# Folding a norm into attention scores, a plain 32-bit last product, and a tail stage moved into the expert loop

### What is the reference?

```python
x = x + focused_linear_attention(layernorm(x), ctx)
x = x + experts(layernorm(x))       # h = x@W1.T ; (val * silu(gate)) @ W2.T ; weighted by the router
# L1 attention
query = layernorm(x) @ Wq
key, value = split(ctx @ Wkv)
scores = einsum('bqd,bkd->bqk', query, key) / sqrt(128)
x = x + einsum('bqk,bkd->bqd', softmax(scores), value)
# L1 feed-forward; W1 is (512, 128), W2 is (128, 512), both made ternary (-1, 0, 1)
h = gelu(layernorm(x) @ ternary(W1).T + b1)
x = x + h @ ternary(W2).T + b2
```

### What was edited?

Third norm: the mean is taken out of the query weights (`wq1_centre`, once at the start), so that the raw residual is transposed (`x2_T`) and multiplied; the rows' reciprocal deviation enters as the scale of the exponential, with the bias minus maximum times that deviation. The scores' constant factor is applied when the folded keys are copied. The exponential is issued once per tile. The first half's third norm, softmax, product with the values and fourth norm sums are all placed in the expert loop, with two changes of ScalarE's function table there, and its fourth norm is applied by VectorE. The two ternary weight passes come two and three chunks later. Behind the loop there are no dummy products. The last down product is one plain 32-bit product for each block, and two of the first half's four stand before the second half's up products.

```diff
-TAIL_WARM = [9, 3, 2, 7, 3]
+LN1_ORDER = [(0, 0), (0, 1), (1, 0), (2, 0), (1, 1), (2, 1)]
...
-            def ff_round(h, c):
-                pool.wait_ge(gelu_ready, FF1_CHUNKS * h + c + 1)
-                nc.gpsimd.tensor_scalar(gelu_hi[h][c][:, :], gelu[h][c][:, :], 1.0, 0.0, ALU.mult, ALU.add).then_inc(gelu_hi_ready, 1)
...
+                nc.scalar.activation(wq_k1T[:, :], val_ps[0][:, 0:B * CTX], ACT.Copy,
+                                     scale=float(1.0 / np.sqrt(C))).then_inc(wqk_ready, 1)
...
-                nc.scalar.activation(s_exp[h][:, t0:t1, :], s_shift[h][:, t0:t1, :], ACT.Exp,
-                                     scale=float(1.0 / np.sqrt(C))).then_inc(s_exp_ready, 1)
+                for t in range(t0, t1):
+                    last = nc.scalar.activation(s_exp[h][:, t, :], part_ps[k][:, (t - t0) * CTX:(t - t0 + 1) * CTX], ACT.Exp,
+                                                bias=s_shift[h][:, t:t + 1], scale=ln_rstd[ln1(k, 0)][:, t:t + 1])
+                last.then_inc(s_exp_ready, 1)
...
-                if n == 24:
+                if n == 20:
                     xn3_columns(0)
+                if n == 23:
+                    nc.scalar.preload_act_table_set("exp_and_others")
+                    softmax_exp(0)
+                    nc.scalar.preload_act_table_set("silu_and_others")
+                if n == 26:
+                    read_probsT(0)
             nc.scalar.preload_act_table_set("exp_and_others")
-            softmax_exp(0)
-            read_probsT(0)
-            for k in (1, 2):
-                xn3_columns(k)
+            xn3_columns(1)
+            xn4_columns(0)
+            xn3_columns(2)
             for k in (1, 2):
                 softmax_exp(k)
             for k in (1, 2):
                 read_probsT(k)
-            normalise(x3[0], ln1(0, 1))
-            xn4_columns(0)
             nc.scalar.preload_act_table_set("gelu_and_others")
-            ff_gelu(0, 0)
-            xn4_columns(1)
-            xn4_columns(2)
-            for c in range(1, FF1_CHUNKS):
+            for c in range(3):
                 ff_gelu(0, c)
+            for k in (1, 2):
+                xn4_columns(k)
+            ff_gelu(0, 3)
...
+            def wq1_centre():
+
+                dve.wait_ge(rest_in, 16)
+                link(nc.vector.bn_stats(wq1_stats[:, :], packed("Wq1T")))
+                link(nc.vector.bn_aggr(wq1_mv[:, :], wq1_stats[:, :]))
+                nc.vector.tensor_scalar(wq1_flat[:, :], packed("Wq1T"), wq1_mv[:, 0:1], None,
+                                        ALU.subtract).then_inc(wq1_ready, 1)
...
-                nc.vector.tensor_tensor(s_shift[h][:, t0:t1, :], sc,
-                                        s_max[h][:, t0:t1].unsqueeze(2).broadcast_to([P, t1 - t0, CTX]),
-                                        ALU.subtract).then_inc(s_shift_ready, 1)
+                dve.wait_ge(rstd_ready, ln1(k, 0) + 1)
+                nc.vector.scalar_tensor_tensor(out=s_shift[h][:, t0:t1], in0=s_max[h][:, t0:t1], scalar=-1.0,
+                                               in1=ln_rstd[ln1(k, 0)][:, t0:t1], op0=ALU.mult,
+                                               op1=ALU.mult).then_inc(s_shift_ready, 1)
...
-                if n == 17:
+                if n == 18:
+                    x2_sums(0)
+                if n == 19:
+                    ln_var_sum(ln1(0, 0))
+                if n == 20:
                     ternary(0)
-                if n == 18:
+                if n == 21:
                     ternary(1)
-                if n == 19:
-                    x2_sums(0)
-                if n == 20:
-                    ln_var_sum(ln1(0, 0))
                 if n == 22:
-                    ln_end(x2[0], ln1(0, 0))
-                if n == 26:
                     softmax_shift(0)
-            softmax_sum(0)
-            add_expert(B * EXPERTS - 1)
+                if n == 24:
+                    softmax_sum(0)
+                if n == 28:
+                    add_att1(0)
+                if n == 29:
+                    ln_sums(x3[0], ln1(0, 1))
+                if n == 30:
+                    ln_var_sum(ln1(0, 1))
+            ln_end(x3[0], ln1(0, 1))
+            add_expert(B * EXPERTS - 2)
...
+            add_expert(B * EXPERTS - 1, range(A0, A1))
             x2_sums(A)
             ln_var_sum(ln1(A, 0), A0, A1)
+            add_expert(B * EXPERTS - 1, range(Z0, Z1))
             x2_sums(Z)
             ln_var_sum(ln1(Z, 0), Z0, Z1)
-            ln_end(x2[1], ln1(A, 0), A0, A1)
-            ln_end(x2[1], ln1(Z, 0), Z0, Z1)
-            add_att1(0)
             softmax_shift(A)
+            xn4_rest(0)
             softmax_shift(Z)
...
-            for c in range(FF1_CHUNKS):
-                ff_rest(0, c)
-            ff_rest(1, 0)
...
+            def x2_T(k):
+
+                h, t0, t1 = PARTS[k]
+                pe.wait_ge(x2_added, TILES * (EXPERTS * (h + 1) - 1) + t1)
+                for t in range(t0, t1):
+                    last = nc.tensor.transpose(part_turn_ps[k][:, (t - t0) * P:(t - t0 + 1) * P], x2[h][:, t, :], ident)
+                last.then_inc(lnT_ps_ready, 1)
...
-                pe.wait_ge(gelu_lo_ready, FF1_CHUNKS * h + c + 1)
-                w = tern[:, 1, c * P:(c + 1) * P]
-                nc.tensor.matmul(y_ps[h][:, :], w, gelu_lo[h][c][:, :], start=False, stop=False, skip_group_check=True)
-                nc.tensor.matmul(y_ps[h][:, :], w, gelu_hi[h][c][:, :], start=False, stop=(c == FF1_CHUNKS - 1),
-                                 skip_group_check=True).then_inc(ff_done, 1)
+                pe.wait_ge(gelu_ready, FF1_CHUNKS * h + c + 1)
+                nc.tensor.matmul(y_ps[h][:, :], tern[:, 1, c * P:(c + 1) * P].bitcast(f32), gelu[h][c][:, :], start=False,
+                                 stop=(c == FF1_CHUNKS - 1), skip_group_check=True).then_inc(ff_done, 1)
...
-                if n == 23:
+                if n == 19:
                     pe.wait_ge(logits_read, 2)
-                    ln_T(side1, ln1(0, 0))
+                    x2_T(0)
+                if n == 21:
+                    pe.wait_ge(scale_read, 1)
+                    scores(0)
                 if n == 25:
-                    pe.wait_ge(abs_ps_ready, 1)
-                    scores(0)
+                    probs_turn(0)
+                if n == 27:
+                    att1_products(0)
             expert_down(B * EXPERTS - 1)
-            probs_turn(0)
-            att1_products(0)
-            pe.wait_ge(silu_ready, B * CHUNKS)
-            keep_warm(gate_ps[0], TAIL_WARM[0])
-            for k in (1, 2):
-                ln_T(part_turn_ps[k], ln1(k, 0), *PARTS[k][1:])
+            pe.wait_ge(gated_ready, B * CHUNKS)
+            x2_T(1)
+            ln_T(side0, ln1(0, 1))
+            x2_T(2)
             for k in (1, 2):
                 scores(k)
             residual_T(0)
-            keep_warm(gate_ps[0], TAIL_WARM[1])
             for k in (1, 2):
                 probs_turn(k)
-            keep_warm(gate_ps[0], TAIL_WARM[2])
             for k in (1, 2):
                 att1_products(k)
-            keep_warm(gate_ps[0], TAIL_WARM[3])
-            ln_T(side0, ln1(0, 1))
-            keep_warm(gate_ps[0], TAIL_WARM[4])
             ff_up_hi()
             ff_up_lo()
-            for k in (1, 2):
-                ln_T(part_ps[k], ln1(k, 1), *PARTS[k][1:])
+            ff_down(0, 0)
+            ln_T(part_ps[1], ln1(1, 1), *PARTS[1][1:])
+            ff_down(0, 1)
+            ln_T(part_ps[2], ln1(2, 1), *PARTS[2][1:])
             residual_T(1)
             ff_up_last()
-            for h in range(B):
-                for c in range(FF1_CHUNKS):
-                    ff_down(h, c)
+            for c in (2, 3):
+                ff_down(0, c)
+            for c in range(FF1_CHUNKS):
+                ff_down(1, c)
```

More of the change, by code:

```diff
@@ L129, in build @@
         k1T = sb("k1T", [P, B * CTX])
+        wq1_stats = sb("wq1_stats", [P, 6])
+        wq1_mv = sb("wq1_mv", [P, 2])
+        wq1_flat = sb("wq1_flat", [P, C])
         wq_k1T = sb("wq_k1T", [P, B * CTX])
@@ L137, in build @@
         ln_var = [sb(f"ln_var_{i}", [P, TILES]) for i in LN]
-        ln_shift = sb("ln_shift", [P, TILES])
         ln_rstd = [sb(f"ln_rstd_{i}", [P, TILES]) for i in LN]
         ln_out_ring = [sb(f"ln_out_{h}", [P, TILES, C]) for h in range(B)]
-        ln_out = [ln_out_ring[h] for h, _t0, _t1 in PARTS0 + PARTS0 + PARTS + PARTS]
+        ln_out = [ln_out_ring[h] for h, _t0, _t1 in PARTS0 + PARTS0 + [PARTS[k] for k, _which in LN1_ORDER]]
         xn1T = per_half("xn1T", [P, N_TOK])
@@ L169, in build @@
         s_max = per_half("s_max", [P, TILES])
-        s_shift = [sb("s_shift", [P, TILES, CTX])] * B
+        s_shift = per_half("s_shift", [P, TILES])
         s_exp = per_half("s_exp", [P, TILES, CTX])
@@ L183, in build @@
         gated = [sb(f"gated_{i}", [P, N_TOK]) for i in range(SW)]
[L184 to L187, removed]
```

(65 more changed lines are left out.)

### What does the profiler show before the change?

One profiled execution on the slowest core, in us unless ns is written; L12 is line 12 of the kernel. 1 busy time (PEld: TensorE's weight loads), 2 busy tenths in 40 slices (PEclk: granted clock), 3 DMA queues, 4 the chain that ended last, 5 costly groups with the idle time before them and its releaser, 6 DMA issues.

```text
span 131.8 us, 2230 instructions
## 1 busy us (share of the span) xinstructions
PE 121.4 (92%) x746; PEld 104.2 (79%) x746; DVE 92.3 (70%) x322; ACT 53.2 (40%) x110; POOL 31.2 (24%) x40
## 2 busy tenths in 40 slices
PE   7998997999999959999999999999999699999780
PEld 6387976989889849898899889899889589977330
DVE  0858789484669947578659977636754987887990
ACT  3559353764423502427222311512317113679402
POOL 1435813312420093000000030000000040347940
PEclk9999999999999999999999999999999999999997
DMA  4998210123000000000000000000000000000004
GB/s 139 292 357 317 70 52 0 30 95 107 12 5 2 0 0 0 2 5 0 0 0 0 0 5 0 0 0 2 0 5 0 0 0 0 0 5 0 0 0 159
DMA packets 3468, 5.48 MB, mean 42 GB/s; under 512 B 385, under 2 KB 1665, under 8 KB 3458
## 3 DMA queue, kind: packets, MB, share of 16 engines
q1 hardware_dynamic: 3456, 5.34, 12.4%
q10 hardware_dynamic: 2, 0.00, 0.0%
HBM read 4.82 MB, written 0.52 MB: 41 GB/s over the span
## 4 chain that ended last, share of the span: by engine, by line
PE 73%; DVE 9%; ACT 5%; DMA 4%; issue 3%; POOL 2%; SPq 1%; ACTq 0%; DVEq 0%
PE expert_ps L1071 21%; PE gate_ps L1036 6%; PE val_ps L1036 6%; PE gate_ps L1039 6%; PE gate_ps L1037 6%; PE val_ps L1039 6%; PE val_ps L1037 6%; DMA w_raw<-w 4%; DVE first_lo L810 2%; DVE last_lo L810 2%; PE gate_ps L931 2%; PE val_ps L931 1%; ACT ln_out L485 1%; PE side L924 1%; DVE ln_stats L581 1%
## 5 line engine op out<-in xcount | busy, mean ns | idle before, releaser
L463 ACT ACTIVATE silu_g<-gate_ps 128x512 f32<-128x512 f32 x32 | 19.1, 598 | 46.6 <-PE gate_ps L1039 41.9
L1071 PEld LDWEIGHTS expert_ps<-w_sb,gated 128*128 128x128 f32 x256 | 30.9, 191 | 1.8 <-DVE x L746 0.6
L1071 PE MATMUL expert_ps<-w_sb,gated 128*128 128x128 f32 x256 | 31.2, 275 | 0.4 <-DVE x L746 0.4
L735 DVE TENSOR_TENSOR gated<-val_ps,silu_g 128x512 f32<-128x512 f32 x32 | 22.0, 689 | 11.0 <-PE val_ps L1039 10.6
L314 POOL TENSOR_TENSOR ln_rstd<-ln_var,neg_half_power 128x2 f32<-128x2 f32 (+1 forms) x12 | 10.2, 853 | 78.9 <-DVE ln_var L588 78.8
L746 DVE SCALAR_TENSOR_TENSOR x<-expert_ps,route,x 128x128 f32<-128x128 f32 x56 | 15.9, 344 | 11.2 <-PE expert_ps L1071 7.5
L1036 PE MATMUL gate_ps<-xn_hi,w_lo 128*128 128x512 f32 x32 | 13.9, 436 | 1.4 <-issue 1.4
L1036 PE MATMUL val_ps<-xn_hi,w_lo 128*128 128x512 f32 x32 | 12.6, 394 | 0.0
L1039 PE MATMUL gate_ps<-xn_lo,w_hi 128*128 128x512 f32 x32 | 12.6, 393 | 0.0
L1037 PE MATMUL gate_ps<-xn_hi,w_hi 128*128 128x512 f32 x32 | 12.6, 392 | 0.0
L1039 PE MATMUL val_ps<-xn_lo,w_hi 128*128 128x512 f32 x32 | 12.5, 392 | 0.0
(11 more groups left out here) (208 smaller groups left out, 191.9 us busy)
## 6 DMA issues: line engine op xcount, KB each, us to landing
w_raw<-w SPq DMA_DIRECT2D x8, 256.0 KB, 4.3
w_sb<-w SPq DMA_DIRECT2D x8, 128.0 KB, 4.2
x_in<-x SPq DMA_DIRECT2D x2, 256.0 KB, 3.3
tw_raw<-ternary_w SPq DMA_DIRECT2D x1, 512.0 KB, 5.7
small<-pack SPq DMA_DIRECT2D x1, 334.0 KB, 3.1
small<-pack SPq DMA_DIRECT2D x1, 274.5 KB, 4.9
out<-q_six SPq DMA_DIRECT2D x1, 256.0 KB, 2.0
out<-q_six SPq DMA_DIRECT2D x2, 128.0 KB, 2.0
```

Source lines behind the costliest of these rows:

```text
L463: nc.scalar.activation(silu_g[n % SG][:, :], gate_ps[n % 2][:, :], ACT.Silu).then_inc(silu_ready, 1)
L735: nc.vector.tensor_tensor(gated[n % SW][:, :], val_ps[n % 2][:, :], silu_g[n % SG][:, :], ALU.mult).then_inc(gated_ready, 1)
L1071: last = nc.tensor.matmul(expert_bank(g, t)[:, t * P:(t + 1) * P], gated[(CHUNKS_PER_EXPERT * g + c) % SW][:, t * P:(t + 1) * P], w2_sb[:, ...
```

### How long did it take before?

| | |
|---|---|
| time, median of 3 | 133.89 us (133.86 to 134.92) |
| the profiled execution's own time | 133.61 us |
| its span in the profile | 131.8 us |
| TensorE products, busy | 121.4 us (92%) |
| TensorE weight loads, busy | 104.2 us (79%) |
| VectorE busy | 92.3 us (70%) |
| ScalarE busy | 53.2 us (40%) |
| GpSimd busy | 31.2 us (24%) |
| mean granted TensorE clock | 0.993 |

### What did the forecast say?

The prediction took TensorE to bound the expert loop and a chain passing between engines, none of them full, to set the end behind it. Its terms, +1.3 - 4.5 - 1.7 = -4.9 us, gave 129.0 us, range 127.7 to 131.8 us.

### Did it help?

Change in run time: -2.7%.

The kernel takes 130.28 us after the change (median; 130.07 to 132.14) beside 133.94 us before: the ratio is 0.9726, 95% interval 0.9692 to 0.9760. It is 3.66 us faster.

The account below looks back on a forecast made before the run.

Parts of the forecast that it names:

- The loop: Expert loop: the first half's turn and product with the values move in and lengthen it, +1.3 us; ScalarE and VectorE additions count nothing.
- The second half's attention: Behind the expert loop: work leaves the chain, not all of it comes back; second half's normalised rows ready 4.5 us earlier.
- three things off the chain: Behind the expert loop: two moved products, 2.01 us of dummy products, ScalarE's 1.66 us first-half normalisation; together 5.3 us removed.
- The last stage: Last down product: six plain 32-bit blocks remain behind the up products, 5.4 us against about 7 us before; 1.7 us gained.
- The clock: Behind the expert loop without dummies: granted clock expected to hold, being 1.00 where TensorE was busy 2.78 of 4 us.
- The way to the other side: Behind the expert loop: granted clock falls to 1.2 GHz, time about 139 us; slower by over 1% given 0.08.
- The price of 11 us: Path behind the expert loop: products take twice as long if the granted clock falls to 1.2 GHz, some 11 us more.

### Why was the prediction right, and which terms were off?

**The outcome.** 129.0 us (127.7 to 131.8) was forecast and 130.28 us measured, 3.66 us faster than before instead of 4.9 us. The main cause is the move of the first half's exponential, turn, product with the values, row sums and fourth norm into the expert loop. With everything but this move in place, and the granted clock held by ten dummy products, the kernel took 132.72 us, a ratio to the kernel before of 0.9920; with the move the ratio is 0.9726. The move is thus worth 2.0 to 2.6 us of the 3.66 us (the lower figure is an estimate and allows for 0.6 us that the order of VectorE's work in that run may have cost). In the traces it adds 1.3 us to the loop, and takes 3.87 us off the stretch from the loop's end to the last product. The rest, about 1.0 us or more, belongs to the folded third norm, the down products that go ahead and the fewer dummies: without the move they take 1.62 us off that stretch (28.97 to 27.35 us), and longer passes in the loop take 0.65 us back. No run parted these. The plain down product alone gained nothing (ratio 1.0022), nor did leaving out the dummies alone (1.0106) or both together (1.0036).

**The loop: +1.3 us predicted, +1.93 us measured.** The forecast counted the two moved products, and they cost what it said (0.44 + 0.89 = 1.33 us). ScalarE's two table loads and VectorE's extra work, which it counted as nothing in the loop, didn't hold up the passes. What it had no term for: a pass of the up products took 395 ns instead of 392 ns in the mean, 192 passes, 0.6 us. With an unused tile that puts the operands that stream through TensorE back to where they lay before, modulo 2048 bytes, the passes took 392 ns, the loop was 0.63 us shorter, and 1.30 us more than before was left.

**The second half's attention: -4.5 us predicted, -3.92 us measured**, from the start of the last but one expert's down product to the second half's fourth norm. The forecast took three things off the chain, with ScalarE's 1.66 us for the first half's fourth norm among them, and counted nothing for VectorE, which "had idle time". On average VectorE is idle in the loop, but this norm falls on the loop's last chunks, where the chain passes to VectorE: it waits for GpSimd's reciprocal deviation (1.02 us), applies the norm in 1.12 us, and only then adds the last but one expert, for which TensorE waits 1.05 us (0.4 us before). Adding the expert first cut TensorE's wait to 0.4 us but made the stretch to the last product 0.32 us longer, while VectorE sat idle 0.30 us longer. So no single wait of TensorE costs there; the rows point to VectorE's amount of work (busy for 3.83 of the 4 us from 104 us on). That this is the missing 0.58 us is a reading of the rows: no run took work off VectorE there.

**The last stage: -1.7 us predicted, -1.57 us measured.** The products themselves gave less than the forecast: six plain blocks behind the up products took 5.17 us (5.4 us forecast), where the eight split ones had taken 6.49 us (about 7 us in the forecast; 5.4 from 7 is 1.6, not 1.7). That is 1.32 us. The other 0.25 us came ahead of them, between the second half's fourth norm and the end of its up products, for which the forecast had no term, so that the sum came so close is in part luck. The forecast tied the gain to the two blocks that go ahead, and that is what counts: the kernel before with a plain product and all eight blocks behind the up products took 134.03 us, ratio 1.0022, with 6.88 us for the eight. The Trainium skill (FP8 and Floating Point Precision, TensorE Precision Notes) has true 32-bit products in four passes; the trace's 0.86 us for a plain product, 3.7 times the 0.23 us of one pass, is near that.

**The clock.** The forecast let the clock hold because TensorE was busy for 2.78 of 4 us in one stretch at full clock. It held at 1.00 from the loop to the last product in the profiled execution; one of the four executions had a mean of 0.974, and where its clock fell isn't known. The reason was weak: such a stretch doesn't tell that the dummies can be left out. In the kernel before, with nothing changed but the dummies left out, TensorE was busy for 2.41 of the 4 us from 104 us on, the granted clock then fell (0.57 in the mean of the next 4 us), and the kernel took 135.44 us, ratio 1.0106. After the change it was busy for 2.69 us of the same 4 us and for 3.45 us of the next, and the clock held. The way to the other side that the forecast named, a fall of the clock, was thus real for the kernel before. With the move undone and no dummies the ratio was 1.0068, and the clock was 0.50 from 116 to 122 us; there TensorE had also waited 1.34 us for VectorE, and the run with ten dummies mended both, so the move's own part in holding the clock isn't shown. The price of 11 us for a fall was too high (and 129.0 and 11 make 140, not 139): the run without dummies lost 1.7 us, and in its profiled execution the clock came back within 4 us both times. The Trainium skill (TensorE: Matmul & The Clock Gate, What's actually happening) says that a clock gate passes half or all of the clock's pulses, by how busy TensorE has been recently; the two levels agree with that run, 0.50 from 110 to 112 us and 1.00 from 112 to 114 us.

### What carries over to other kernels?

Work of one half that waits on several engines in turn can pay when it goes into another stage that one engine bounds: here it cost 1.3 us there and took 3.9 us off the tail. Trading split products for plain ones gained nothing by itself, as TensorE then needed 6.88 us where the helpers had taken 6.49 us. With two of the eight blocks multiplied earlier, while TensorE would have waited, the six left took 5.17 us; whether split blocks could go ahead as well, no run shows. Try the removal of dummies together with what fills the pauses: alone it made this kernel 1.1% slower, and after the whole change the clock held without them.

### What did the hardware show that I had not expected?

The place of the operands in on-chip memory changed the length of TensorE's passes: 395 ns in the mean with the tiles as the change left them, 392 ns with 1504 unused bytes ahead of them, at the same granted clock of 1.00; 0.63 us over the loop. Both places are multiples of the element size. Which of the moved tiles matters, and why, these runs don't tell. And in the kernel before without its dummies the granted clock fell to half behind the loop, where TensorE's longest wait ahead of the fall was 0.7 us.
